# Three top-k selections: from four rounds of eight key bits to three rounds of 10, 11 and 11 bits, with a weight transfer requested earlier

**Profile.** The page is one execution under the profiler, slowest core; times in us unless marked ns, Lnnn a source line. Parts: engine busy times, 40 slices in busy tenths (PEclk is TensorE's granted clock), DMA queues, the critical chain, the costliest instruction groups (busy, mean ns, idle before and its releaser), DMA issues.

```text
span 174.5 us, 4564 instructions; the slowest of 8 cores (172.7 to 174.5 us)
## 1 busy us (share of the span) xinstructions
PE 163.3 (94%) x1726; PEld 117.9 (68%) x1726; DVE 108.2 (62%) x365; ACT 88.9 (51%) x253; POOL 41.7 (24%) x76
## 2 busy tenths in 40 slices
PE   6986999989999999999999999999989998999990
PEld 2544488868898989787888888888835434344560
DVE  4159797989899998984251507400267656647632
ACT  3047545867977979695736565445521003702100
POOL 5032101816372827434216410000000000000000
PEclk9999699999999999999999999999999999999999
DMA  5999943030403030221000000000599902894004
GB/s 124 227 301 324 375 123 120 6 120 4 120 4 120 4 124 14 112 73 51 0 0 0 0 4 2 0 0 0 133 257 352 336 14 76 283 337 150 6 4 120
DMA packets 10886, 19.29 MB, mean 111 GB/s; under 512 B 1216, under 2 KB 7920, under 8 KB 10480
## 3 DMA queue, kind: packets, MB, share of 16 engines
q1 hardware_dynamic: 10576, 18.92, 34.8%
q10 hardware_dynamic: 288, 0.07, 0.2%
HBM read 18.47 MB, written 0.52 MB: 109 GB/s over the span
## 4 chain that ended last, share of the span: by engine, by line
PE 73%; DMA 11%; DVE 9%; issue 2%; ACT 2%; POOL 1%; DVEq 0%; SPq 0%; ACTq 0%
PE ps_f L857 30%; DMA wp_over<-wp_t 11%; PE ps_o L857 10%; PE ps_s L857 8%; PE ps_v L857 7%; PE ps_qk L857 7%; PE ps_t L932 4%; PE ps_t L857 3%; PE ps_f L932 2%; DVE high L1651 2%; PE ps_v L1109 1%; DVE qk_rot L1418 1%; DVE rope_s L1561 1%; DVE ps_qk L1581 1%; DVE low_ge L1639 1%
## 5 line engine op out<-in xcount | busy, mean ns | idle before, releaser
L691 ACT ACTIVATE ps_f<-ps_f 128x512 f32<-128x512 f32 x31 | 18.1, 583 | 20.8 <-PE ps_f L857 20.8
L857 PE MATMUL ps_f<-h_hi,pat_hi 128*128 128x512 f32 x62 | 24.6, 397 | 0.0
L857 PE MATMUL ps_f<-h_hi,pat_lo 128*128 128x512 f32 x62 | 24.2, 391 | 0.0
L857 PE MATMUL ps_f<-h_lo,pat_hi 128*128 128x512 f32 x62 | 24.2, 390 | 0.0
L857 PE MATMUL ps_t<-filler,ones_b 128*128 128x512 bf16 (+1 forms) x66 | 17.9, 358 | 0.0
L596 POOL TENSOR_TENSOR rstd<-var_eps,nhalf 128x1 f32<-128x1 f32 x16 | 8.8, 551 | 26.8 <-DVE var_eps L1301 26.8
L857 PEld LDWEIGHTS ps_f<-h_hi,pat_lo 128*128 128x128 f32 x62 | 11.6, 188 | 2.5
L857 PEld LDWEIGHTS ps_f<-h_hi,pat_hi 128*128 128x128 f32 x62 | 11.6, 188 | 2.4
L857 PEld LDWEIGHTS ps_f<-h_lo,pat_hi 128*128 128x128 f32 x62 | 11.7, 188 | 2.2
L1376 DVE TENSOR_TENSOR blocks<-ps_s,later_sb 128x512 f32<-128x512 f32 x16 | 10.2, 681 | 0.5 <-PE ps_s L857 0.5
L713 ACT ACTIVATE hT<-ps_t,modT 128x128 f32<-128x128 f32 x16 | 6.5, 457 | 7.9 <-DVE modT L1347 6.6
(11 more groups left out here) (254 smaller groups left out, 389.9 us busy)
## 6 DMA issues: line engine op xcount, KB each, us to landing
wp_own<-wp_t SPq DMA_DIRECT2D x7, 512.0 KB, 3.9
wp_over<-wp_t SPq DMA_DIRECT2D x1, 2560.0 KB, 12.9
pat_raw<-pat_t SPq DMA_DIRECT2D x1, 2048.0 KB, 9.9
wp_over<-wp_t SPq DMA_DIRECT2D x1, 2048.0 KB, 19.2
outpat_sb<-outpat SPq DMA_DIRECT2D x1, 2048.0 KB, 16.6
wmod_sb<-wmod SPq DMA_DIRECT2D x1, 1024.0 KB, 9.7
wout_sb<-wout_t SPq DMA_DIRECT2D x1, 1024.0 KB, 10.0
wmod_sb<-wmod SPq DMA_DIRECT2D x2, 256.0 KB, 4.1
```

The costliest lines, as they stand in the source:

```text
L691: act.activation(group_bank(n)[:, :], group_bank(n)[:, :], ACT.Gelu, accum_out=acc[:, b, j, half:half + 1]).then_inc(gelu_done, 1)
L857: return pe.matmul(out_ap, lhsT, rhs, start=start, stop=stop, skip_group_check=True)
```

**Starting point.**

| | before |
|---|---|
| median of 3 runs | 176.82 us (176.38 to 177.2) |
| profiled execution | 176.31 us |
| its span, slowest core | 174.5 us (the cores: 172.7 to 174.5 us) |
| mean granted TensorE clock of that core | 0.988 |
| busy: PE, DVE, ACT, POOL | 163.3, 108.2, 88.9, 41.7 us |

**Computes.**

```python
h = layernorm(x) * (1 + ca) + sa
x = x + ga * attention(h)                       # causal linear attention, 16 heads, gated
h = layernorm(x) * (1 + cb) + sb
# ffn, for each of the 4 sequences (S = 1024, d_model = 256)
input_acts = gelu(h @ input_patterns.T).mean(over S)              # 2048 values
top 256 of them kept, the rest 0                                  # selection 0
process_acts = gelu(input_repr @ process_input_weights.T)         # 1024 values
top 128, softmax over them, weighted sum of process_values        # selection 1
output_acts = gelu(aggregated @ output_input_weights.T)           # 2048 values
top 256, weighted sum of output_patterns -> one row, added to all rows   # selection 2
x = x + gb * row
```

**Patch.** The key is now cut into rounds of 10, 11 and 11 bits: 32 upper buckets each, and 32, 64 and 64 lower ones. The tiles of the lower digits lie with the 16 columns innermost. In the first round they are compared in f32 and complemented on VectorE. For the rounds behind it GpSimd turns the digits into bf16, VectorE compares bf16 with bf16 (`compare_b`), and ScalarE complements the result, in pieces. Part of that comparing is moved ahead of or between the counts. In selection 0 the first 10 columns are prepared in full while the last ones are still being computed. WP_AHEAD goes from 4 to 7. Lines taken out of the selection code are cut here.

```diff
-WP_AHEAD = 4
-DIGIT = 4
-LEVELS = 1 << DIGIT
-ROUNDS = 32 // (2 * DIGIT)
+WP_AHEAD = 7
+LEVELS = 32
+LOWS = (32, 64, 64)
+SHIFTS = (22, 11, 0)
+TOPS = (27, 17, 6)
+ROUNDS = len(LOWS)
+MOST = max(LOWS)
...
+        low_ge = place_over("low_ge", [P, ROUNDS, MOST, JIN], BF16)
+        low_lt = place_over("low_lt", [P, ROUNDS, MOST, JIN], BF16)
+        steps_b = place_over("steps_b", [P, MOST, JIN], BF16)
...
-        LATE = JIN - 2
+        EARLY, LATE = JIN - 6, JIN - 2
         def pieces(n, J):
-            return ((0, LATE), (LATE, J)) if n == 0 else ((0, J // 4 + 3), (J // 4 + 3, J))
-        def lows_of(r, i, piece):
-            return (ROUNDS + 1) * r + (piece + 1 if i == 0 else i + 2)
...
+            pool.tensor_copy(steps_b[:], steps[:].unsqueeze(2).broadcast_to((P, MOST, JIN))).then_inc(bf16_ready, 1)
+            def digits_to_bf16(js, cut):
+                pool.wait_ge(digit_ready, cut)
+                pool.tensor_copy(digits_b[:, 1:ROUNDS, js], digits[:, 1:ROUNDS, js]).then_inc(bf16_ready, 1)
+            for n, piece in enumerate(((EARLY, LATE), (LATE, JIN))):
+                digits_to_bf16(slice(*piece), 2 * ROUNDS + ROUNDS * n)
+            for r in (1, 2):
+                digits_to_bf16(slice(0, SEL[r][0]), 3 * ROUNDS + ROUNDS * (r - 1) + ROUNDS)
...
-            def complement(r, i, piece):
-                first, end = pieces(r * ROUNDS + i, SEL[r][0])[piece] if i == 0 else (0, SEL[r][0])
-                js = slice(first, end)
-                act.wait_ge(low_ge_ready, lows_of(r, i, piece))
-                act.activation(low_lt[:, i % 2, js, :], low_ge[:, i % 2, js, :], ACT.Identity, scale=-1.0,
-                               bias=1.0).then_inc(low_lt_ready, 1)
+            def complement(i, js):
+                act.activation(low_lt[:, i, :, js], low_ge[:, i, :, js], ACT.Identity, scale=-1.0,
+                               bias=1.0).then_inc(act_lt_ready, 1)
             for i in range(1, ROUNDS):
-                complement(0, i, 0)
+                act.wait_ge(dve_ge_ready, 4 + i)
+                complement(i, slice(EARLY, LATE))
+            for i in range(1, ROUNDS):
+                act.wait_ge(dve_ge_ready, 7 + i)
+                complement(i, slice(LATE, JIN))
+            def complements(r):
+                J = SEL[r][0]
+                for i in range(1, ROUNDS):
+                    for piece in ((1, 0) if r == 2 and i == 2 else (0, 1)):
+                        act.wait_ge(dve_ge_ready, ges_of(r, i, piece))
+                        complement(i, slice(*pieces(ROUNDS * r + i, J)[piece]))
             act.wait_ge(proc_ps, 1)
             act.activation(part[:], ps_s[0][:, 0:E], ACT.Copy).then_inc(part_ready, 1)
             act.wait_ge(pa_ps, 1)
                            ACT.Gelu).then_inc(vals_ready, 1)
...
-                        pe.wait_ge(high_ready, 2 * n + piece + 1)
-                        pe.wait_ge(low_ge_ready, lows_of(r, i, piece))
+                        pe.wait_ge(high_ready, highs_of(n, piece))
+                        pe.wait_ge(dve_ge_ready, ges_of(r, i, 2 if r == 0 and i and piece else piece))
                         for j in range(first, end):
-                            mm(count_bank(n)[:, 0:LEVELS], high[:, j, 0:P], low_ge[:, i % 2, j, :], j == 0, False)
-                        pe.wait_ge(low_lt_ready, lows_of(r, i, piece))
+                            mm(count_bank(n)[:, 0:LOWS[i]], high[:, j, 0:P], low_ge[:, i, 0:LOWS[i], j], j == 0, False)
+                        if n == 0:
+                            pe.wait_ge(dve_lt_ready, (1, 4, 5)[piece])
+                        elif r == 0 and piece == 0:
+                            pe.wait_ge(dve_lt_ready, i + 1)
+                        elif r == 0:
+                            pe.wait_ge(act_lt_ready, 2 + i)
+                        elif i == 0:
+                            pe.wait_ge(dve_lt_ready, 5 + r)
+                        elif r == 2 and i == 2:
+                            pe.wait_ge(act_lt_ready, 12)
+                        else:
+                            pe.wait_ge(act_lt_ready, 4 * r + 2 * i - 1 + piece)
                         for j in range(first, end):
-                            last = mm(count_bank(n)[:, 0:LEVELS], high[:, j, 1:P + 1], low_lt[:, i % 2, j, :],
+                            last = mm(count_bank(n)[:, 0:LOWS[i]], high[:, j, 1:P + 1], low_lt[:, i, 0:LOWS[i], j],
                                       False, j == J - 1)
                     last.then_inc(counts_ps, 1)
                     if r == 1 and i == 0:
...
+            def key_halves(vals, js, times):
+                bits = vals[:, js].bitcast(I32)
+                dve.tensor_scalar(flip_hi[:, js], bits, 31, 0x7FFFFF00, ALU.arith_shift_right,
+                                  ALU.bitwise_and).then_inc(key_parts_ready, 1)
+                dve.tensor_scalar(key_lo[:, js], key_all[:, js], 0xFF, None, ALU.bitwise_and).then_inc(key_parts_ready, 1)
+                dve.wait_ge(key_parts_ready, 3 * times - 2)
+                dve.scalar_tensor_tensor(out=key_hi[:, js], in0=bits, scalar=-0x100, in1=flip_hi[:, js],
+                                         op0=ALU.bitwise_and, op1=ALU.bitwise_xor).then_inc(key_parts_ready, 1)
+            def first_residual(js, times):
+                dve.wait_ge(key_parts_ready, 3 * times)
+                dve.tensor_scalar(resid[:, 1, js], key_hi[:, js], float(1 << 31), None, ALU.add).then_inc(resid_ready, 1)
+            def low_digit(i, js):
+                dve.tensor_scalar(digits[:, i, js], key_all[:, js], SHIFTS[i], LOWS[i] - 1, ALU.logical_shift_right,
+                                  ALU.bitwise_and).then_inc(digit_ready, 1)
+            def compare(i, js, tile, op, ready):
+                shape = (P, LOWS[i], js.stop - js.start)
+                dve.scalar_tensor_tensor(out=tile[:, i, 0:LOWS[i], js], in0=digits[:, i, js].unsqueeze(1).broadcast_to(shape),
+                                         scalar=0.0, in1=steps[:, 0:LOWS[i]].unsqueeze(2).broadcast_to(shape),
+                                         op0=ALU.subtract, op1=op).then_inc(ready, 1)
+            def complement(i, js, times):
+                dve.wait_ge(dve_ge_ready, times)
+                dve.tensor_scalar(low_lt[:, i, 0:LOWS[i], js], low_ge[:, i, 0:LOWS[i], js], -1.0, 1.0, ALU.mult,
+                                  ALU.add).then_inc(dve_lt_ready, 1)
+            def compare_b(i, js, turned_over):
+                dve.wait_ge(bf16_ready, turned_over)
+                dve.tensor_tensor(low_ge[:, i, :, js], digits_b[:, i, js].unsqueeze(1).broadcast_to((P, MOST, js.stop - js.start)),
+                                  steps_b[:, :, js], ALU.is_ge).then_inc(dve_ge_ready, 1)
             def highs(n, js, rest, below):
                                          scalar=below, in1=levels[:, n % ROUNDS:n % ROUNDS + 1, :].broadcast_to(shape),
                                          op0=ALU.subtract, op1=ALU.is_ge).then_inc(high_ready, 1)
+            def flags_of(n, K):
+                i = n % ROUNDS
+                dve.wait_ge(counts_ps, n + 1)
+                dve.scalar_tensor_tensor(out=flags[0:LEVELS, 0:LOWS[i]], in0=count_bank(n)[0:LEVELS, 0:LOWS[i]],
+                                         scalar=float(K), in1=units[0:LEVELS, i, 0:LOWS[i]], op0=ALU.is_ge, op1=ALU.mult,
+                                         accum_out=found[0:LEVELS, i % 2:i % 2 + 1]).then_inc(found_ready, 1)
             def input_sums(piece):
                 js = slice(*pieces(0, JIN)[piece])
                 dve.tensor_tensor(sums[:, js], acc[:, 0, js, 0], acc[:, 0, js, 1], ALU.add).then_inc(sums_ready, 1)
                 dve.wait_ge(sums_ready, piece + 1)
+            def first_round_of_inputs(K):
+                for piece, columns in enumerate(pieces(0, JIN)):
+                    js = slice(*columns)
+                    input_sums(piece)
+                    all_bits(sums, js, piece + 1)
+                    highs(0, js, sums, 0.0)
+                    low_digit(0, js)
+                    if piece < 2:
+                        low_digit(1, js)
+                        low_digit(2, js)
+                    dve.wait_ge(digit_ready, ROUNDS * piece + 1)
+                    compare(0, js, low_ge, ALU.is_ge, dve_ge_ready)
+                    if piece == 0:
+                        dve.wait_ge(digit_ready, ROUNDS)
+                        for i in range(1, ROUNDS):
+                            compare(i, js, low_ge, ALU.is_ge, dve_ge_ready)
+                        for i in range(ROUNDS):
+                            complement(i, js, i + 1)
+                    if piece == 1:
+                        complement(0, js, 4)
+                    if piece == 2:
+                        compare(0, js, low_lt, ALU.is_lt, dve_lt_ready)
+                        low_digit(1, js)
+                        low_digit(2, js)
+                        flags_of(0, K)
+                    key_halves(sums, js, piece + 1)
```

(139 more changed lines are left out.)

**Outcome.** Slower: a run takes 9.6% more time than it did.

The changed kernel took 193.75 us (median of 4 runs, 192.7 to 195.78) against 177.01 us (4 runs, 176.38 to 178.18) for the kernel before: a ratio of 1.096, 95% interval 1.089 to 1.103. The forecast was 174.0 us. The profiled execution took 192.7 us; its slowest core spans 190.7 us at a mean granted clock of 0.919, where the kernel before had 174.5 us and 0.988.

The account below looks back on a forecast made before the run. It took the dependent steps inside each selection and, behind selection 0, the second process-weights transfer as bounds; 0.4 + 1.3 + 0.8 + 0.3 = 2.8 us takes 176.8 to 174.0 us, range 172.4 to 176.0.

Parts of the forecast that it names:

- the sum's term for the matmuls: In a round of selection 0, count matmuls with 64 instead of 16 columns add 0.1 to 0.2 us.
- strongest way to the other side: Matmuls read 64 columns at a stride slowly, bf16 comparisons no faster than f32: 0.5 us more per round, ending at 177.8 us.
- the chance of 0.06 for slower: Whole kernel: chance 0.06 for slower, beside 0.83 for faster and 0.11 for within 0.5%.
- The rival that 64 columns are slow in themselves: Count matmuls, columns outermost in memory: width itself costs, pitch stays near 118 ns, time 191 to 195 us; no chance given.
- Selection 0 was to gain 1.3 us: Selection 0: one of four rounds of 1.93 us goes, the others grow; 1.3 us gained.
- a round was put at 2.3 us: A round of selection 0 grows from 1.93 to about 2.3 us through wider flags and matmuls.
- the first round, which was only said to end earlier: Selection 0's first round should end earlier: only two columns remain and flags come ahead of the preparation; no size given.
- Selection 1 was to gain 0.8: Selection 1, half the columns: about 1.0 us gained, less 0.2 in its first round; 0.8 in the sum.
- Selection 2 was to gain 0.3: Selection 2: rounds of 2.4 to 2.8 us, the first 0.7 longer, low tile near the path; 0.3 us gained.
- The early request: Second process-weights transfer behind selection 0, requested about 4 us earlier, leaves the path; 0.4 us gained.

**Why the prediction was wrong.**

**The main cause** is how the count matmuls read. The change lays the low tiles with the 16 columns of keys innermost, so that a matmul reads its 64 values 32 bytes apart. Such a matmul comes every 118 ns; with the values side by side, the loops of the engines that write them turned to match, and all else of the change kept, it comes every 27 to 30 ns, and the kernel takes 174.71 us instead of 193.75. The order of values in memory and in the loops is worth 19.0 us, more than the whole loss of 16.7 (the two were timed apart, each beside the kernel before: ratios 0.984 and 1.096). The step of the reads alone does it too: from 16 to 8 bytes, with a few more and smaller instructions for the writers, a matmul goes from 117 to 60 ns and the kernel from 192.26 to 180.89 us (one run each).

**The step that failed** was the sum's term for the matmuls, "64 instead of 16 columns in the matmuls 0.1 to 0.2" us for a round. A round of 16 columns of keys spent 3.94 us in its 32 matmuls of 64 columns instead of about 1.05: 2.9 us, some fifteen to thirty times the term. There are four such rounds and two of half the size, 160 of these matmuls at about 90 ns too much, 14 us. The prediction did name the reads with a step, together with bf16 comparisons no faster than the others, as its strongest way to the other side, but put both at 0.5 us a round and 177.8 us (0.5 us in eight or nine rounds, on 174.0 us, makes 178.0 to 178.5). The reads were the right mechanism with a size six times too small. The comparisons did not come slow: 640 elements took 0.49 us in bf16 and 0.82 us in the other form. None of the rows that the forecast used has a matmul that reads with a step, so nothing bounded the price, and the chance of 0.06 for slower was a guess.

**The clock was not in the sum at all.** It fell to 0.50 within each selection, in selection 0 between 135 and 137 us, with slow matmuls running since 131.09 us, and the plain work behind took longer: 6.76 us from selection 1 to selection 2 instead of 4.29. Between and behind the selections the loss is 2.9 us, of which 0.35 stay with fast matmuls too (4.64 us for the same stretch). It is a consequence of the slow matmuls: with fast ones, the same fillers and the same order of work, the clock of the core whose rows are used here stayed at 1.00 through the same stretch, and no core's fell below 0.97 over 120 to 170 us. With values 8 bytes apart (60 ns a matmul) the cores of one execution parted, 174.5 us at a mean clock of 0.999 and 179.1 us at 0.956, so the clock, the difference between them that the records show, goes with 4.6 us at that spacing. The Trainium skill (TensorE: Matmul & The Clock Gate, Part 1) says that the clock follows how busy TensorE has been. Here the profile's busy column read 2.00 of 2.00 us (133 to 135 us) ahead of the fall, so that column by itself gave no warning.

**The rival that 64 columns are slow in themselves** fell: 27 ns with neighbouring values at the full clock.

**What the rest of the forecast was worth** is seen in the kernel with neighbouring values, core 0 beside core 0 of the kernel before. Selection 0 was to gain 1.3 us and gained 1.39 (7.88 against 9.27), with luck in the parts: a round was put at 2.3 us, and the two took 2.66 (129.84 to 132.50) and 2.33 (132.50 to 134.83), while the first round, which was only said to end earlier, took 1.87 us instead of 2.46. Selection 1 was to gain 0.8 and gained 0.83. Selection 2 was to gain 0.3 and lost 0.29 (9.93 against 9.64). The 0.3 was the best end of the prediction's own terms: three rounds of 1.93 us less 0.7 us and two rounds of 2.4 to 2.8 us is between 0.3 gained and 0.5 lost. The first round was 0.67 us longer (3.50 against 2.83), and the next took 3.10 us, because VectorE, with 1024 low elements to compare for a round, works from 158.31 to 161.41 us without a wait; the last took 2.31. The early request was given 0.4 us. It takes the transfer off the path as said, but taking it back to the old moment cost 3.4 us in the medians, of which the trace shows 1.36 us as TensorE's wait. The total, 174.0 us forecast and 174.71 measured, is that of a kernel that the change was not.

**Why no other order of the tiles was free:** with neighbouring values in memory but the loops left alone, the step sat in the writes (640 elements in 3.30 us instead of 0.82), and the kernel took 210.16 us. In the kernel before, columns innermost made the writes slow (1.26 us for 256 elements instead of 0.43) and cost 9 us, of which a part goes with a clock that fell to 0.50 from 138 us on, though its matmuls went only from 26 to 32 ns. Of all instructions measured here only the bf16 comparison gains by columns innermost, 0.49 us against 0.81 for 640 elements: 0.3 us on VectorE, bought with 2.9 us on TensorE. The Trainium skill (VectorE: DVE Perf Modes, Mode 2×_1P) asks for 16-bit elements with a step of one for two results a cycle. The two durations agree: with values innermost one digit is held for 64 values, which is no such step.

**What to carry to other kernels.**

Before a tile is transposed for the engine that writes it, count the 16-byte pieces that each of its readers touches per instruction, and price them from a row with such a step; if there is none, the range has to hold a multiple of the matmul's time, not some per cent. Turn layout and loops together, so that writer and reader both run through neighbours. And after a chain is shortened, look at which transfer ends next: the shorter selections paid only with the weights requested earlier.

**What the runs showed of the hardware.**

- A moving operand in bf16 of 64 values: 27 to 30 ns a matmul with neighbours at a granted clock of 1.00 and 52 at 0.50; 60 at a step of 8 bytes; 117 to 118 at 16 and at 32 bytes, the last the same at 1.00 and at 0.50; 32 values at 32 bytes about 60, 16 values 32. The slow cases come to some 1.85 ns for each 16 bytes touched. The Trainium skill (Advanced Engine Details and Errata, SBUF Cachelines) tells of 16-byte lines and full speed from two hits on a line; the equal times at 16 and 32 bytes agree with the lines, but two hits on a line (8 bytes, 60 ns) were half speed here, and the measurement decides.
- Writing 2-byte elements with a step of 32 or 128 bytes cost VectorE and ScalarE 4 to 5 ns an element ((1.26 - 0.16)/256 and (3.30 - 0.16)/640 us, with 0.16 us for a small instruction), against about 1.1 ns.
- A matmul that is slow because of its operand keeps the record of TensorE full while the granted clock falls: 2.00 us busy of 2.00 from 133 to 135 us, and 0.50 by 137 us.
